# Moving GpSimd's norm ahead of the candidates' sums in gating units, and spreading the last batch's norm over six rounds

**Profiler page.** The page is one execution under the profiler, slowest core; times in us unless marked ns, Lnnn a source line. Parts: engine busy times, 40 slices in busy tenths (PEclk is TensorE's granted clock), DMA queues, the critical chain, the costliest instruction groups (busy, mean ns, idle before and its releaser), DMA issues. The chain is left out here.

```text
span 2841.9 us, 78357 instructions
## 1 busy us (share of the span) xinstructions
PE 2672.8 (94%) x27878; PEld 2037.5 (72%) x27878; DVE 2202.4 (77%) x8352; ACT 2219.9 (78%) x4501; POOL 1913.4 (67%) x2020
## 2 busy tenths in 40 slices
PE   5999999999999999999999999689999999999788
PEld 3777877777777777777777777566666666666644
DVE  5566876776876876876776765699999999999676
ACT  3888888888888888888888887368878777878566
POOL 2787887887887887887887878324455455455134
PEclk7999999999999999999999999878888778878799
DMA  4000000000000000000000100200000000000001
GB/s 110 1 1 1 9 1 1 9 1 1 9 1 1 8 1 1 9 1 1 9 1 1 42 1 2 108 1 0 0 0 0 0 0 0 0 0 0 2 21 39
DMA packets 12272, 27.88 MB, mean 10 GB/s; under 512 B 1592, under 2 KB 6200, under 8 KB 11840
## 3 DMA queue, kind: packets, MB, share of 16 engines
q1 hardware_dynamic: 12096, 25.74, 2.7%
HBM read 17.33 MB, written 8.40 MB: 9 GB/s over the span
## 5 line engine op out<-in xcount | busy, mean ns | idle before, releaser
L316 POOL TENSOR_TENSOR probs_l<-probs,probs_h 128x512 fp32r<-128x512 f32 x1024 | 1302.7, 1294 | 302.6 <-ACT probs_h L412 297.9
L411 ACT ACTIVATE probs<-bank 128x512 f32<-128x512 f32 x1024 | 641.5, 626 | 266.8 <-PE bank L765 173.0
L600 DVE TENSOR_REDUCE maxes<-ring 128x1 f32<-128x512 f32 x1024 | 659.4, 686 | 181.5 <-PE ring L745 180.4
L412 ACT ACTIVATE probs_h<-bank 128x512 fp32r<-128x512 f32 x1024 | 644.1, 629 | 0.0
L764 PE MATMUL bank<-q_hh,k_hl 128*128 128x512 f32 x1024 | 424.5, 415 | 1.8 <-ACT probs_h L412 1.6
L765 PE MATMUL bank<-q_lm,k_h 65*128 65x512 f32 x1024 | 405.8, 396 | 0.0
L775 PE MATMUL obank<-probs_h,x_l 128*128 128x512 f32 x1024 | 404.5, 395 | 0.0
L777 PE MATMUL obank<-probs_h,x_h 128*128 128x512 f32 x1024 | 403.1, 394 | 0.0
L776 PE MATMUL obank<-probs_l,x_h 128*128 128x512 f32 x1024 | 402.4, 393 | 0.0
L745 PE MATMUL ring<-k_hl,q_hh 128*128 128x512 f32 x1024 | 339.6, 412 | 12.0 <-DVE maxes L600 7.3
L1186 ACT ACTIVATE low_hot<-obank 128x512 f16<-128x512 f32 x512 | 297.1, 605 | 54.1 <-PE obank L1431 40.9
(11 more groups left out here) (282 smaller groups left out, 4933.5 us busy)
## 6 DMA issues: line engine op xcount, KB each, us to landing
xt<-in_x SPq DMA_DIRECT2D x8, 512.0 KB, 8.3
x<-out_x SPq DMA_DIRECT2D x1, 4096.0 KB, 12.6
out_x<-x SPq DMA_DIRECT2D x16, 256.0 KB, 2.0
out_x<-xt SPq DMA_DIRECT2D x7, 512.0 KB, 2.6
mod<-out_x SPq DMA_DIRECT2D x3, 512.0 KB, 15.2
spare<-in_w_q SPq DMA_DIRECT2D x2, 512.0 KB, 5.7
spare<-in_w_qT SPq DMA_DIRECT2D x2, 512.0 KB, 7.2
hot_rule<-in_hot_rule SPq DMA_DIRECT2D x1, 1024.0 KB, 8.3
```

The source lines that it names most:

```text
L316: nc.gpsimd.tensor_tensor(probs_l[:, i, :], probs[:, s % 4, :], probs_h[:, i, :].bitcast(F32), ALU.subtract).then_inc(low_ready, 1)
L411: nc.scalar.activation(probs[:, s % 4, :], st[s % 4], ACT.Exp)
L412: nc.scalar.activation(probs_h[:, i, :], st[s % 4], ACT.Exp).then_inc(st_free[s % 4], 1)
L600: nc.vector.tensor_reduce(maxes[:, i, k:k + 1], ring[bank_of(at)][:], AX.X, ALU.max).then_inc(rows_maxed, 1)
```

**Starting point.**

| what | us |
|---|---|
| time, median of 3 runs | 2839.82 (2839.14 to 2845.86) |
| profiled execution, its own time | 2843.74 |
| span of the profiled execution | 2841.9 |
| busy PE, DVE, ACT, POOL over the span | 2672.8, 2202.4, 2219.9, 1913.4 |
| unit from 2060.74 to 2089.27, which gates up: length, DVE busy, PE busy | 28.53, 26.24, 24.70 |
| unit from 2089.27 to 2115.09, ordinary: length, DVE busy, PE busy | 25.82, 25.39, 24.43 |
| GpSimd's gate-up of the unit at 2060.74: start, duration | 2063.41, 2.36 |
| GpSimd's norm in an ordinary unit: first start, last end | 2090.49, 2095.78 |
| candidates' sums in the unit at 2060.74: last end | 2061.99 |
| VectorE's first use of those sums, and its next step after the best | 2065.87, 2067.39 |
| lengths of six of the seven units that gate up | 28.79, 28.53, 28.45, 28.45, 28.14, 28.14 |
| second layer, starts of ScalarE's mixing shares in rounds 0 to 3 | 2718.80, 2733.50, 2750.34, 2767.17 |
| the same in rounds 4 and 5 | 2781.93, 2796.69 |

**Task.**

```python
# end of layer 0
sx, ix = top_k(sim[0], 8)
sy, iy = top_k(sim[1], 8)
all_scores = sx[..., :, None] + sy[..., None, :]
scores, pk = top_k(all_scores, 8)
h = softmax(scores) * gelu_new(einsum('bnd,bnhkd->bnhk', x, down_embed[indices]))
x = x + gb * einsum('bnhk,bnhkd->bnd', h, up_embed[indices])
# layer 1
h = layernorm(x) * (1 + ca) + sa
norm = maximum(norm(h, axis=-1), 1e-12)
q, kv, a = split((h / norm * sqrt(d) * gamma) @ W_qkva.T)
y = associative_scan(a_j * a_i, a_j * kv_i + kv_j)   # a through sigmoid
x = x + ga * q * y
h = layernorm(x) * (1 + cb) + sb
x = x + gb * rwkv_ffn(h)
```

**Modification.** In a unit that gates up (`i == 3`) GpSimd waits for the one-hots of the current unit and then does `second_roots` and `modulated` ahead of `candidates`; `gate_up` follows the candidates. In the other units the order is the old one. In the second layer the whole-batch steps `last_normed`, `last_squares`, `last_units` and `last_modulated` take four tiles at a time, and are issued in rounds -1 and 0, 1 and 2, 3 and 4, and (modulated) 1 and 2, at each round's end; the floor moves from the start of round 2 to that of round 3, the power from the end of round 1 to that of round 2 on GpSimd. The constants of `last_steps` follow.

```diff
--- before.py
+++ after.py
@@ -1622,11 +1622,15 @@
             def batch_of_units(b):
                 for i in range(4):
                     u = 4 * b + 1 + i
+                    if i == 3:
+                        pool.wait_ge(hots_ready, 2 * u + 2)
+                        second_roots(u - 1)
+                        modulated(u - 2, b)
                     candidates(u + 1)
                     if i == 3:
                         pool.wait_ge(out_full, 4 * b + 4)
                         gate_up(b + 1)
-                    if not (isinstance(b, int) and i == 0):
+                    elif not (isinstance(b, int) and i == 0):
                         second_roots(u - 1)
                         modulated(u - 2, b - 1 if i == 0 else b)
                     less_best(u + 1)
@@ -1758,27 +1762,27 @@
                         mix(b, k, of_r, 4, xr_ready)
                 if b + 1 < B:
                     second_rstd(b + 1)
-                if b == 1:
-                    pool.wait_ge(last_steps, 7)
+                if b == 2:
+                    pool.wait_ge(last_steps, 10)
                     nc.gpsimd.tensor_tensor(r_norm[:], floored[:], half_neg[:, 0:TB], ALU.pow).then_inc(last_steps, 1)
 
         @block.scalar
         def _(act):
-            def last_normed():
+            def last_normed(k):
                 act.wait_ge(last_steps, 3)
-                for t in range(TB):
+                for t in range(4 * k, 4 * k + 4):
                     made = nc.scalar.activation(h[:, t], x2[:, (B - 1) * TB + t], ACT.Identity, bias=shift[:, t:t + 1], scale=rstd[:, 0, t:t + 1])
                 made.then_inc(last_steps, 1)
 
-            def last_squares():
-                act.wait_ge(last_steps, 5)
-                for t in range(TB):
+            def last_squares(k):
+                act.wait_ge(last_steps, 6 + 2 * k)
+                for t in range(4 * k, 4 * k + 4):
                     made = nc.scalar.activation(units[:, (B - 1) * TB + t], h[:, t], ACT.Square, accum_out=squares[:, t:t + 1])
                 made.then_inc(last_steps, 1)
 
-            def last_units():
-                act.wait_ge(last_steps, 8)
-                for t in range(TB):
+            def last_units(k):
+                act.wait_ge(last_steps, 11)
+                for t in range(4 * k, 4 * k + 4):
                     made = nc.scalar.activation(units[:, (B - 1) * TB + t], h[:, t], ACT.Copy, scale=r_norm[:, t:t + 1])
                 made.then_inc(last_steps, 1)
 
@@ -1826,12 +1830,12 @@
                     shares(b, 0, of_r)
                     shares(b, 1, of_k)
                     shares(b, 1, of_r)
-                if b == -1:
-                    last_normed()
-                if b == 1:
-                    last_squares()
-                if b == 2:
-                    last_units()
+                if b in (-1, 0):
+                    last_normed(b + 1)
+                if b in (1, 2):
+                    last_squares(b - 1)
+                if b in (3, 4):
+                    last_units(b - 3)
 
         @block.vector
         def _(dve):
@@ -1852,13 +1856,14 @@
                 dve.wait_ge(last_steps, 2)
                 nc.vector.scalar_tensor_tensor(shift[:], mean_var[:, 0, :, 0], -1.0, rstd[:, 0], ALU.mult, ALU.mult).then_inc(last_steps, 1)
 
-            def last_modulated():
-                dve.wait_ge(last_steps, 4)
-                link(nc.vector.scalar_tensor_tensor(h[:], spread(scale_rows[:, B - 1], 1, TB), 1.0 / ROOT_D, h[:], ALU.mult, ALU.mult))
-                nc.vector.tensor_tensor(h[:], h[:], spread(shift_rows[:, B - 1], 1, TB), ALU.add).then_inc(last_steps, 1)
+            def last_modulated(k):
+                four = h[:, 4 * k:4 * k + 4]
+                dve.wait_ge(last_steps, 5 + 2 * k)
+                link(nc.vector.scalar_tensor_tensor(four, spread(scale_rows[:, B - 1], 1, 4), 1.0 / ROOT_D, four, ALU.mult, ALU.mult))
+                nc.vector.tensor_tensor(four, four, spread(shift_rows[:, B - 1], 1, 4), ALU.add).then_inc(last_steps, 1)
 
             def last_floor():
-                dve.wait_ge(last_steps, 6)
+                dve.wait_ge(last_steps, 9)
                 nc.vector.tensor_scalar(floored[:], squares[:], NORM_EPS * NORM_EPS, None, ALU.max).then_inc(last_steps, 1)
 
             def scan(b, k):
@@ -1917,7 +1922,7 @@
             variance_of(0, last_steps)
             for b in range(-1, B + 1):
                 scanning, back, mixing = b + 1 < B, 0 <= b < B, b > 0
-                if b == 2:
+                if b == 3:
                     last_floor()
                 if mixing:
                     gated(b - 1, 0)
@@ -1944,8 +1949,8 @@
                     variance_of(1, var2_ready)
                 if b == -1:
                     last_shift()
-                if b == 0:
-                    last_modulated()
+                if b in (1, 2):
+                    last_modulated(b - 1)
 
         @block.tensor
         def _(pe):
@@ -1956,7 +1961,7 @@
 
             def turn_units(b, k):
                 if b == B - 1 and k == 0:
-                    pe.wait_ge(last_steps, 9)
+                    pe.wait_ge(last_steps, 13)
                 if b:
                     pe.wait_ge(x_scanned, 2 * b - 1 + k)
                 turn(ring[k], lambda i: units[:, b * TB + 4 * k + i]).then_inc(turned, 1)
```

**Outcome.** The edit hardly moved the run time (-0.19%).

The kernel took 2838.99 us (median of 20 runs, 2835.17 to 2843.3) against 2844.78 us for the kernel before (20 runs, 2839.14 to 2848.05): ratio 0.9981, 95% interval 0.9974 to 0.9987. That is about 5.4 us less (3.7 to 7.4), or 5.8 us by the medians. The three runs of the kernel before that were known ahead had a median of 2839.82 us; over 20 runs it lies 5.0 us higher, which concerns the absolute time only.

A forecast was written before the change was run, and what follows sets the result against it. VectorE was taken to set the pace in the experts' loop, ScalarE in the second layer's rounds of 14.76 us. The sum was 2839.8 - 17.6 + 7.4 = 2829.6 us, range 2825 to 2833.5 us.

The forecast's parts named there:

- Gating units become as long as ordinary ones: Experts' loop: with GpSimd's norm started behind the one-hots, the exponential no longer waits; seven gating units give about 17.6 us.
- The collision with that search: Experts' loop: early norm collides with VectorE's top-8 search, sums come late, gating units keep two thirds of their excess; 2841 us.
- The squares wait 4.1 us and two rounds grow by 5.0 us each: Second layer: ScalarE stands 4.1 us for same-round modulation, then squares for 1.2 us; two rounds, 10.0 us for 2.1 us.
- Half bursts cost 0.91 us a round: Second layer: a whole burst of squares lengthened its round by 2.08 us; half a burst should cost 0.91 us.
- The layer norm in halves saves 0.2 us: Second layer: doing the layer norm in halves gives back 0.2 us.
- The second layer loses 7.4 us in all: Second layer: the squares' added time, less 0.3 us from scaled halves and 0.2 us from the norm, loses about 7.4 us.
- The sum, 10.2 us faster: Whole kernel: 2839.8 - 17.6 + 7.4 = 2829.6 us, 0.36% faster.

**Why the prediction was right in kind and wrong in size.**

The main cause of the measured outcome: two parts that work against each other. GpSimd's new order in the seven units that gate up takes about 15 us off (alone it measured 2826.97 against 2842.26 us), because the exponential no longer waits for GpSimd: 21.6 us of ScalarE's idle time became 0. The second layer gives 10.3 us of it back (142.29 to 152.61 us; the halves alone measured 2852.12 against 2842.26 us), because the squares of each half now wait 4.07 us for a modulation that VectorE issues at the end of the same round, and TensorE, which stands for 4.73 us meanwhile, comes out of it at half its clock. With the modulation one round earlier the layer took 141.40 us and the kernel 2825.02 us.

The forecast gave 0.66 to more than 0.3% faster and 0.31 to a change within 0.3%; the measured 0.19% is the second.

The steps, one by one:

- **Gating units become as long as ordinary ones, 17.6 us for seven: right, and within what the runs can tell.** All seven waits are gone and a unit takes 25.92 us on the average. The loop's gain is 17.5 us against the profile from which the forecast was made and 15.5 us against another profile of the same loop; alone the order measured 15.3 us by the medians (interval 10.8 to 18.8). The norm beside VectorE's top-8 search lost nothing: its last three operations took 0.61, 0.73 and 0.72 us, and in ordinary units of the kernel before 0.61, 0.73 and 0.73 us. The collision with that search, which the forecast named as its way to the other side, did not come.
- **The squares wait 4.1 us and two rounds grow by 5.0 us each over an undisturbed round: the wait was right, the price of a round was not.** The wait measured 4.07 us twice. The rounds grew from 14.76 to 21.74 and 21.12 us, 7.0 and 6.4 us. This is the step that failed: it priced the wait as a shift of everything behind it, at the durations of the kernel before, and left out what the wait does to TensorE. It named ScalarE as the engine that paces these rounds, but in an undisturbed one (2781.93 to 2796.69 in the kernel before) TensorE is busy for 14.33 of 14.76 us and ScalarE for 11.17, so slower products lengthen the round. TensorE stood 4.73 us, the granted clock fell to 0.50, and the products behind the wait took up to 2.04 us instead of 1.10. With spare products in the wait the same rounds took 19.86 and 19.85 us, 5.1 us over 14.76, which is what was forecast; so the clock's share is 3.1 us (21.74 + 21.12 - 19.86 - 19.85).
- **Half bursts cost 0.91 us a round: right.** Rounds 3 and 4, with half of the scaling each, took 15.67 us, 0.91 over 14.76.
- **The layer norm in halves saves 0.2 us: too low, but small.** From the layer's first instruction to the first mixing shares it took 19.37 us instead of 21.62, and round 0 took 15.98 instead of 14.70 us, so 1.0 us less in all. A part of this is again the clock: TensorE's wait ahead of it fell from 4.98 to 3.45 us, and the two products behind the first, slow in both, from 3.21 to 2.50 us.
- **The second layer loses 7.4 us in all: it lost 10.3.** 7.4 + 3.1 for the clock, less 0.8 for the norm, is 9.7; the rest are terms under half a microsecond, such as 0.3 us in the last round.
- **The sum, 10.2 us faster: about 5.4 us measured (3.7 to 7.4).** About 3 us of the gap are the second layer's price. The other 2 us are the difference between the 17.6 us forecast for GpSimd's order and the 15.3 us that it measured alone, which its interval does not resolve. The absolute time, 2838.99 us against 2829.6 forecast (2825 to 2833.5), has a further part of 5.0 us: the three runs that the forecast started from lay that much under the median of 20. From that median the same sum gives 2834.6 us, still 4.4 us under the measured time.

The warning stood in the trace of the kernel before. Ahead of round 0 TensorE waited 4.98 us, and the product behind that wait took 2.07 us, where a product of the same kind took 1.02 us at 2718.53:

```profile
2713.19 2.07 PE L1969 MATMUL ring<-xnT,w_qkva 128*128 128x512 f32 x2 [4.98 <-ACT xnT L1787]
...
2718.53 1.02 PE L1969 MATMUL ring<-xnT,w_qkva 128*128 128x512 f32 x2
```

From 2713.19 to 2718.10 the granted clock was 0.54. In round 1 of the same trace TensorE already waited 1.71 us for ScalarE. With the forecast's own terms, 4.1 us of wait more and a burst of squares of 1.2 instead of 2.3 us, that wait becomes about 4.7 us, and it measured 4.73: a gap like the one ahead of round 0, a second and a third time.

**What to carry to other kernels.**

When a step is split and moved in a software pipeline, write beside each wait the round and the place in it where its producer is issued: a consumer at one engine's end of a round that waits for a producer at another engine's end of the same round pays the difference of their ends, here 4.07 us, while one round of distance makes it free. Where a forecast adds a wait of some microseconds to a chain through TensorE, price the work behind it at both clock levels, from a place in the trace where TensorE has stood as long. Work on an engine that shares a chain is best put into idle time that ends before the chain needs the engine: here GpSimd's wait of 5.03 us for the top-8 values took in the norm of 5.15 us almost whole.

**What the runs showed of the hardware.**

- TensorE's clock fell in rounds 1 and 2 of the second layer, where rounds 0 and 3 ran at 1.00. In round 1, over a stretch with 1.10 us of work in 5.82 us the granted clock was 0.79 on the average, over the next 4.32 us 0.50, and over the stretch behind them 0.99. In the kernel before, a wait of 1.71 us in the same round left it at 1.00. Five products of no use, 4.46 us of work in the wait, kept it at 1.00 and took 3.1 us off the layer.
- GpSimd's copy of 32x128 f16 took 4.36 us beside VectorE's 4.41 us comparison of 128x8192 f16 (2047.62 against 2047.42, they end 0.15 us apart) and 0.28 us elsewhere in the same unit, while its fp32 norm beside the top-8 search kept its durations. That speaks for starting GpSimd's norm behind the one-hots, as here; no run started it earlier. The Trainium skill, GPSIMD Engine Reference, section "Key points", says that GpSimd shares its SBUF interfaces with VectorE and contends with some of its instructions; the trace agrees, with 4.36 us against 0.28.
- Identical code up to the second layer reached it 2.8 us apart in two profiled executions (2697.18 and 2694.42), while the layer itself repeated within 0.2 us (142.29 and 142.49; 152.61 and 152.63). For effects of a few microseconds a stage's own length says more than the span.
